# The maximum over 25 gathered rows as one strided reduction, and a second PSUM bank for layer 0's output and the neighbour codes

**Profiler page.** One profiled execution on the slowest core, in us unless ns is written; L12 is line 12 of the kernel. 1 busy time (PEld: TensorE's weight loads), 2 busy tenths in 40 slices (PEclk: granted clock), 3 DMA queues, 4 the chain that ended last, 5 costly groups with the idle time before them and its releaser, 6 DMA issues.

```text
span 6103.7 us, 40103 instructions
## 1 busy us (share of the span) xinstructions
PE 2676.0 (44%) x10074; PEld 1697.8 (28%) x10074; DVE 2948.9 (48%) x7237; ACT 1464.4 (24%) x1489; POOL 3042.8 (50%) x3204
## 2 busy tenths in 40 slices
PE   1222243544444544445344354444444444444469
PEld 0111122322222322223223232232332222322346
DVE  4444444544445544445444454444544445544465
ACT  3111112222122221123221222212222112221224
POOL 5566546445455454564544644445545455454430
PEclk6555566666666666666666666666766666666689
DMA  6444434443334443344433444334444333443320
GB/s 253 138 134 140 136 116 134 145 142 131 115 128 152 140 151 116 120 141 141 150 123 116 134 143 143 125 117 131 149 141 141 114 129 130 140 145 117 121 95 25
DMA packets 228391, 809.25 MB, mean 133 GB/s; under 512 B 59466, under 2 KB 60372, under 8 KB 207828
## 3 DMA queue, kind: packets, MB, share of 16 engines
q0 software_dynamic: 153600, 419.64, 22.8%
q1 hardware_dynamic: 56308, 321.91, 14.2%
q10 hardware_dynamic: 18432, 67.12, 2.8%
HBM read 690.98 MB, written 119.54 MB: 133 GB/s over the span
## 4 chain that ended last, share of the span: by engine, by line
another core or an unknown queue 26%; PE 26%; DVE 23%; issue 18%; ACT 4%; DVEq 1%; POOL 1%; DMA 0%; ACTq 0%; SPq 0%; POOLq 0%
PE acc L1317 12%; DVE highest L836 9%; PE bank L1253 5%; DVE lin L860 3%; PE pen L1306 2%; PE pen L1303 2%; PE bank L1270 1%; DVE stat L697 1%; DVE top L770 1%; DVE key L776 1%; DVE highest L833 1%; PE acc L1262 1%; ACT h_t L614 1%; POOL near L461 1%
## 5 line engine op out<-in xcount | busy, mean ns | idle before, releaser
L461 POOL DMA_INDIRECT near<-table_dram,idx x3200 | 3042.6, 951 | 2845.8 <-DVE agg L841 1333.7
L1317 PE MATMUL acc<-hid,wgt 128*128 (+1 forms) x4096 | 1113.4, 425 | 380.0 <-issue 365.5
L1253 PE MATMUL bank<-w_sb,h_t 128*128 128x256 f32 x1024 | 447.5, 612 | 1442.9 <-ACT h_t L614 1310.1
L1317 PEld LDWEIGHTS acc<-hid,wgt 128*128 128x128 f32 x4096 | 855.4, 214 | 549.1 <-issue 412.5
L836 DVE TENSOR_TENSOR highest<-near,highest 128x512 f32<-128x512 f32 x1280 | 889.9, 695 | 184.2 <-DVE highest L836 87.2
L1253 PEld LDWEIGHTS bank<-w_sb,h_t 128*128 128x128 f32 x1024 | 300.1, 307 | 1546.0 <-ACT h_t L614 1344.8
L614 ACT ACTIVATE h_t<-bank 128x512 f32<-128x512 f32 x128 | 75.9, 593 | 2639.3 <-remote 1465.9
L852 DVE SCALAR_TENSOR_TENSOR x_q<-bank,x_q 128x256 f32<-128x256 f32 x128 | 54.1, 423 | 1325.4 <-PE bank L1255 1147.2
L926 DVE SCALAR_TENSOR_TENSOR wgt<-pen,a_slope,lin 128x512 f32<-128x512 f32 x512 | 365.4, 746 | 661.3 <-remote 377.7
L506 ACT ACTIVATE nm_t<-adj_i,big_c 128x2048 bf16<-128x2048 int32 x128 | 499.4, 3950 | 4.3 <-DMA adj_i<-in_adj_dram 4.3
L539 ACT ACTIVATE lin<-a_b,a_rise 128x512 f32<-128x512 f32 x468 | 317.4, 716 | 666.9 <-issue 343.7
(11 more groups left out here) (139 smaller groups left out, 2238.1 us busy)
## 6 DMA issues: line engine op xcount, KB each, us to landing
adj_i<-in_adj_dram SPq DMA_DIRECT2D x128, 1024.0 KB
nmask_dram<-nm_t ACTq DMA_DIRECT2D x128, 512.0 KB
nm_q<-nmask_dram SPq DMA_DIRECT2D x29, 2048.0 KB
near<-table_dram,idx POOLq DMA_INDIRECT x3200
h_q<-table_dram SPq DMA_DIRECT2D x32, 512.0 KB
x_q<-in_x_dram SPq DMA_DIRECT2D x32, 512.0 KB
xmid_dram<-x_q SPq DMA_DIRECT2D x32, 512.0 KB
o_q<-xmid_dram SPq DMA_DIRECT2D x32, 512.0 KB
```

Source lines behind the costliest of these rows:

```text
L461: pool.indirect_dma_start(out=near[:, t % 2, k, :], out_offset=None, in_=table, in_offset=bass.IndirectOffsetOnAxis(ap=idx[:, t, k:k + 1], ...
L1253: nc.tensor.matmul(bank1[:, 0:C], cat_t[:, k * P:(k + 1) * P], w0_sb[:, k, :], start=(k == 0), stop=False)
L1317: mm = nc.tensor.matmul(acc[:, t, 0:C + 1], wgt[:, c % 2, i * QR + t * P:i * QR + (t + 1) * P], hid[:, bass.ds(batch * NJ + j, 1), 0:C + 1 ...
```

**Old kernel.**

| what | value |
|---|---|
| time, median of 3 | 6103.55 us (6090.57 to 6116.32) |
| profiled execution | 6105.51 us, its span 6103.7 us |
| PE busy | 2676.0 us (44%) |
| DVE (VectorE) busy | 2948.9 us (48%) |
| ACT (ScalarE) busy | 1464.4 us (24%) |
| POOL (GpSimd) busy | 3042.8 us (50%) |
| granted TensorE clock, mean | 0.662 of full speed |
| chain that ended last | another core or an unknown queue 26%, PE 26%, DVE 23%, issue 18%, ACT 4% |

**Computes.**

```python
def _L0_gnn_ref(A, X, W, b):            # A: (8, 2048, 2048), X: (8, 2048, 256), S = 25
    mask = A != 0
    neg_inf = jnp.float32(-jnp.inf)
    pri = -jnp.arange(N, dtype=jnp.float32)
    scores = jnp.where(mask, pri, neg_inf)
    vals, idx = jax.lax.top_k(scores, S)
    valid = vals > neg_inf
    feats = jax.vmap(lambda x, i: x[i])(X, idx)
    feats = jnp.where(valid[..., None], feats, neg_inf)
    agg = feats.max(axis=2)
    degree = mask.sum(axis=-1)
    agg = jnp.where((degree <= S)[..., None], jnp.maximum(agg, 0.0), agg)
    h = jnp.concatenate([X, agg], axis=-1)
    return jax.nn.relu(jnp.einsum('bnf,fo->bno', h, W) + b)

h = jnp.maximum(_layernorm(x, axis=-1), 0.0)
x = x + _L0_gnn_ref(adj, h, L0_gnn_W, L0_gnn_b)
h = jnp.maximum(_layernorm(x, axis=-1), 0.0)
x = x + _L1_gnn_ref(h, adj, L1_gnn_W, L1_gnn_a, L1_gnn_bias)   # masked softmax attention
```

**Modification.** The maximum of a tile becomes one `tensor_reduce` over `near` seen as (partition, feature, neighbour): the 25 values of one feature lie 1 KB apart in a partition. The bank that held `highest` becomes `bank2`. Layer 0's output and the packed words go there, and the transposes, the rows of scores and the row maxima stay in `bank1`; TensorE now waits only for the bank that it writes. The packing of the first pair of words is placed ahead of the attention's setup in TensorE's program, where it stood behind it.

```diff
-        highest = psum("highest", [P, 2 * C], F32)
+        bank2 = psum("bank2", [P, 512], F32)
...
             def index_words(q, pair):
-                words = bank1[:, :].rearrange("p (u g) -> p u g", u=2)
+                words = bank2[:, :].rearrange("p (u g) -> p u g", u=2)
...
             def maximum(s, t):
                 dve.wait_ge(near_in[t % 2], 16 * S * (2 * s + t // 2 + 1))
-                pair = lambda k: near[:, t % 2, k:k + 2, :].rearrange("p a c -> p (a c)")
-                mx_n = Count()
-                nc.vector.tensor_tensor(highest[:, :], pair(0), pair(2), ALU.max).then_inc(mx_step, 1)
-                for k in range(4, S - 1, 2):
-                    dve.wait_ge(mx_step, mx_n.next())
-                    nc.vector.tensor_tensor(highest[:, :], pair(k), highest[:, :], ALU.max).then_inc(mx_step, 1)
-                dve.wait_ge(mx_step, mx_n.next())
-                nc.vector.tensor_tensor(agg[:, t % 2, :], near[:, t % 2, S - 1, :], highest[:, 0:C], ALU.max
-                                        ).then_inc(mx_step, 1)
-                dve.wait_ge(mx_step, mx_n.next())
-                nc.vector.tensor_tensor(agg[:, t % 2, :], agg[:, t % 2, :], highest[:, C:2 * C], ALU.max).then_inc(agg_made, 1)
-                dve.sem_clear(mx_step)
+                nc.vector.tensor_reduce(agg[:, t % 2, :], near[:, t % 2, :, :].rearrange("p k c -> p c k"), AX.X, ALU.max
+                                        ).then_inc(agg_made, 1)
...
             def residual0(s, t, lo):
-                nc.vector.scalar_tensor_tensor(x1_q[:, t, :], bank1[:, 0:C], 0.0, x_q[:, t, :], ALU.max, ALU.add
+                nc.vector.scalar_tensor_tensor(x1_q[:, t, :], bank2[:, 0:C], 0.0, x_q[:, t, :], ALU.max, ALU.add
...
-            def bank_free():
-                pe.wait_ge(b1_free, b1.n + 1)
-                pe.wait_ge(b2_free, b2.n + 1)
...
             def index_prep(q, pair):
-                bank_free()
-                b2.next()
+                pe.wait_ge(b2_free, b2.next())
...
             def layer0(s, t):
-                bank_free()
-                b1.next()
+                pe.wait_ge(b1_free, b1.next())
...
-                b2.next()
+                pe.wait_ge(b2_free, b2.next())
                 for k in range(2 * KC):
-                    nc.tensor.matmul(bank1[:, 0:C], cat_t[:, k * P:(k + 1) * P], w0_sb[:, k, :],
+                    nc.tensor.matmul(bank2[:, 0:C], cat_t[:, k * P:(k + 1) * P], w0_sb[:, k, :],
...
                 gathered(0)
+                if "index" in stages:
+                    index_prep(s + 1, 0)
                 if "attend" in stages:
                     attend_setup(a)
-                if "index" in stages:
-                    index_prep(s + 1, 0)
                 gathered(1)
```

More of the change, by code:

```diff
@@ L270, in two_layers @@
         ix_step = sem("ix_step")
-        mx_step = sem("mx_step")
         idx_ready = sem("idx_ready")
@@ L1227, in index_prep @@
                 pe.wait_ge(nm_made, T * q + 2 * pair + 2)
-                bank_free()
-                b2.next()
+                pe.wait_ge(b2_free, b2.next())
                 members = nm_t[:, :, :].rearrange("p u (q t g h) -> p (u q) t g h", q=QB, t=T, h=GB // T)
-                words = bank1[:, :].rearrange("p (b g) -> p b g", b=2 * QB)
+                words = bank2[:, :].rearrange("p (b g) -> p b g", b=2 * QB)
                 for k in range(GB):
@@ L1250, in layer0 @@
                 pe.wait_ge(b1_free, b1.n + 1)
-                b2.next()
+                pe.wait_ge(b2_free, b2.next())
                 for k in range(2 * KC):
-                    nc.tensor.matmul(bank1[:, 0:C], cat_t[:, k * P:(k + 1) * P], w0_sb[:, k, :],
+                    nc.tensor.matmul(bank2[:, 0:C], cat_t[:, k * P:(k + 1) * P], w0_sb[:, k, :],
                                      start=(k == 0), stop=False)
-                nc.tensor.matmul(bank1[:, 0:C], ones_b[:, :], bias_rows[:, 0:C], start=False, stop=True
+                nc.tensor.matmul(bank2[:, 0:C], ones_b[:, :], bias_rows[:, 0:C], start=False, stop=True
                                  ).then_inc(b2_full, 1)
```

**Estimate beforehand.** POOL's gathers pace the loop but wait for VectorE's maxima; +4.5, about -1, -2 and +4.5 make +6 us a step, times 32 about +190, less at both ends +140: 6240 us, range 5760 to 6380.

**After the run.** The kernel now needs 9.2% more time.

The changed kernel takes 6671.21 us (median; 6641.12 to 6686.62), the kernel before 6105.25 us: a ratio of 1.092, 95% interval 1.090 to 1.094. It is 566 us slower, where 140 us had been forecast.

The account below looks back on a forecast made before the run.

Parts of the forecast that it names:

- The direction: Whole kernel: forecast to become slower, with chance 0.54, against 0.38 for faster and 0.08 for the same.
- The path of the sum: Per step: first tile +4.5 us, second about -1 and -2, third +4.5, fourth hidden behind gathers; sum +6 us.
- the stretched maximum: Second tile of each step, whose thirteen passes run 14.1 us: the single pass was to save about 1 us.
- the freed bank: Second tile of each step: the freed bank and earlier words were to save a further 2 us.
- The price of the stride: VectorE's pass over 6400 elements 1 KB apart: 7.0 us if contiguous, about 13.5 us with ScalarE's factor of 2.1.
- two unstretched tiles of a step: First tile, releasing a gather, and third, ahead of the next step's indices: +4.5 us each on the path.
- The rival that was stated: Stride free on VectorE, hinted by 168 ns for 16 elements: 10 us or so saved per step, near 5800 us; faster 0.38.

**Why the prediction was wrong.**

The direction was right, the size was not: 6240 us (5760 to 6380) was forecast and 6671.21 us measured, against 6105.25 us before. The direction owes something to luck, for most of the loss came from a step that the forecast had booked as a gain.

**Main cause.** POOL lost a pause. The single pass is quicker than the thirteen in just the one tile per step, tile 1, where they were stretched: thirteen instructions that hand over to each other by signals took 14.6 us there in the median, the one pass takes 10.9 us. That maximum releases the gather of tile 3, which now follows the gather of tile 2 at once, where POOL had paused for 5.4 us. TensorE's work for tile 1 had been done at the start of a fresh run of gathers. Now it falls late into a run that goes on, and there its signals come late: from the end of TensorE's record of tile 1's transposes to their copy on ScalarE it takes 32.6 us in place of 0.0. The next step's indices come that much later, POOL waits 39.3 us for them in place of 14.4, and a step takes 208.2 us in place of 187.9. With the pause put back by one more wait on POOL, and the strided pass as it was, the kernel took 6187.6 us: 484 of the 566 us are the lost pause. With POOL delayed by only half a microsecond at that place it took 6670.0 us. One step of the kernel before had its thirteen passes done in 8.9 us and no pause either, and took 202.4 us.

**The path of the sum, which failed.** The prediction named the stretched maximum, and booked its shortening as a gain of about 1 us, with 2 us more from the freed bank. It is the step that cost the time: some 17 us of a step (208.2 against 191.1 with the pause put back). An engine that had been waiting, POOL, got its release sooner, and what it then did at once collided with work of TensorE that nobody had been waiting for. The prediction asked what each wait is worth to the engine that waits, and not what that engine starts when it is let go. The profile before had the hint: the copy of tile 3's transposes waited 52.4 us for a signal for which the profile shows no sender ("remote"), in a stretch where POOL gathered two tiles without a pause.

**The price of the stride, too high.** About 13.5 us was forecast for the pass, from ScalarE, which took 2.1 times as long for elements 16 bytes apart as for contiguous ones; 2.1 times the 7.0 us of contiguous elements is nearer 14.7, so even by its own ratio the figure was loose. VectorE took 10.96 us for 6400 elements 1 KB apart, 1.71 ns each, 1.6 times the 1.07 ns that its passes over contiguous elements took; the 168 ns of an instruction on 16 such elements, from which the other way was argued, had told nothing. The prediction had 4.5 us more for each of two unstretched tiles of a step; they took 2.1 us more (11.0 against 8.9). The Trainium skill ("SBUF — State Buffer", section "Door 1: The DMA port swizzle") has an access that crosses to a new 16-byte line pay a penalty. The 1.71 ns against 1.07 ns are in line with that, but the two are different instructions and no run has a contiguous reduction, so how much of the 0.64 ns between them is the stride's is not shown.

**The freed bank, right in sign.** It was booked at 2 us of a step. With the bank and the order of the change and the thirteen passes the kernel took 5983.2 us, 1.8% less than before, 4.1 us of a step (187.9 to 183.8); what each of the two gave there was not separated. In the changed kernel the order has no part that can be seen: with the packing put back behind the attention's setup it took 6665.7 us. With the reduction put alone into the kernel before it took 6738.0 us, so the bank eases the loss and does not cause it. The strided pass with a pause, on top of bank and order, is 204 us more than the thirteen passes (6187.6 against 5983.2). Two tiles at 2.1 us are 4.2 of the 7.3 us of a step between them (191.1 against 183.8); the rest stays open. Pass, bank and order together, with the pause kept, come to 1.5% over the kernel before, some 85 us, where the forecast had 140.

**The rival that was stated.** It had the stride for free, with a time near 5800 us (its sum, 2 + 7 + 2, is 11 us of a step and not 10). That the pass takes 10.96 us and not 7 speaks against it. Its sum also leaves out the same thing as the forecast's: a shorter pass would have brought the maximum of tile 1 forward still more, and so the pause would be expected to go as well. No run shows that.

What is open: why TensorE's signals come late in that stretch, and whether TensorE works slowly there or only its signals are late. The stretch ends 5 to 7 us after the last gather of a run is issued. In one step two VectorE instructions that each wait for a group of five small matmuls started 13.3 us apart in it, where gathers are issued 1.25 us apart. The data of a gather lands 2.4 us after its issue there, as elsewhere outside the step's large loads, so the gathers do not pile up in their queue; in that step the DMA engines were busy for 35% of those 13 us; and from 0.9 ms to 5.0 ms, which is nearly all of the loop, no packet of the instruction queues was moved. How long a pause has to be is open as well: both added waits that helped last until the copy that needs the late signal is done.

**What to carry to other kernels.**

Ahead of making an off-path wait shorter, ask what the waiting engine starts when it is let go, and which engine's work will then run beside it; a pause of a producer can be worth more than the time it costs, as a pause of some 5 us was worth 17 us of a step here (208.2 to 191.1). Where a wait has no sender in the profile ("remote") and ends soon after another engine's long run of DMA issues, try a wait that parts the run; it won 484 us in one place here and 228 us in another. And price an operation on the engine that will run it and at the size it will have: neither another engine's ratio nor a tiny instruction gave the cost of the stride.

**What the runs showed of the hardware.**

- VectorE's reduction over 25 values 1 KB apart took 10.83 to 11.10 us for 6400 float32 elements, 1.71 ns each, and was the same in the part of a step in which thirteen dependent instructions took 14.6 us in place of 8.9 us.
- Late in a run of gathers issued by GpSimd 1.25 us apart, signals of TensorE arrived up to tens of microseconds after the end of its record: 46.2 us in the median for tile 3's transposes before the change, 32.6 us for tile 1's after it. Those of work that began some 5 us or more after the run's last issue came at once. A gap of 0.8 us did not part two runs; gaps of 5.1 to 5.8 us did. The cause is not known.
- A wait more made the kernel faster: parting the gathers of tiles 0 and 1 brought the kernel before from 6107.1 to 5879.2 us, 3.7% less.
